# Two transformer layers on eight cores: early output weights, and a selected-groups chain in smaller pieces

### Which function is being tuned?

```python
# layer 1, attention: 16 heads of 64; W_out is what the code calls w_l1o
x = x + softmax(q @ k.T / 8) @ v @ W_out.T + b_out      # q, k, v from layernorm(x)
# layer 1, groups: what the code calls w_fs1, w_fq, w_fk, w_fv, w_fo
xn = layernorm(x)
groups = xn.reshape(b, s // 16, 16, d).mean(axis=2)     # 128 groups of 16 tokens
h = relu(groups @ Ws1 + bs1)
probs = softmax((h @ Ws2 + bs2)[..., 0])
top_idx = top_k(probs, 64)                              # 64 of the 128 groups
sel = groups[top_idx]
Q, K, V = sel @ Wq, sel @ Wk, sel @ Wv                  # 16 heads of 64
out_g = (softmax(Q @ K.T / 8) @ V) @ Wo
x = x + scatter(out_g)                                  # each selected group's row to its 16 tokens
```

### Which lines change?

The output weights of layer 1 have one semaphore per piece. Pieces 0 to 2 go to P4, where the projection weights were, each after the projection that read its place last; piece 3 goes to P0 + 6144, without waiting for the bound. The fills wait for pieces 0 to 2, the last two chunks for piece 3. A vector of 513 numbers moves from P4 to P3 + 12288. In the groups' chain, the transposition starts per half; ScalarE makes the bfloat16 copy of the groups; squares, norms and largest norms go by quarters among the products; the context products wait for one head pair's exponentials each; the inverse is exp(-ln z) on ScalarE, by halves, in place of VectorE's reciprocal; the output product goes by halves of its inner dimension; ScalarE rounds the result from PSUM, and VectorE forms the remainder from PSUM in one instruction.

```diff
# GpSimd, loads
+                else:
+                    po.wait_ge(self.t_fl[1], s, p1.groups[("q", hp, 3)])
+                    j = hp - 6
+                    po.dma(self.pl(P4 + j * 2048, 2048),
+                           self.d["w_l1o"][:, j * 2048:j * 2048 + 2048],
+                           self.d_w1o[j])
+                if hp == 6:
+                    po.wait_ge(self.t_fl[1], s, p1.groups[("v", 3, 14)])
+                    po.dma(self.pl(P4 + 4096, 2048),
+                           self.d["w_l1o"][:, 4096:6144], self.d_w1o[2])
...
-            po.wait_ge(self.t_fl[1], s, p1.groups[("nb", 7, 0)])
-            for at, w, ev in ((P0, "w_l1o", self.d_w1o),
-                              (P0 + 8192, "w_fq", self.d_fq)):
-                for j in range(4):
-                    if j:
-                        po.wait_ge(ev, s, j - 1)
...
+            po.dma(self.pl(P0 + 6144, 2048), self.d["w_l1o"][:, 6144:8192],
+                   self.d_w1o[3])
+            for j in range(4):
+                if j:
+                    po.wait_ge(self.d_fq, s, j - 1)
+                po.dma(self.pl(P0 + 8192 + j * 2048, 2048),
+                       self.d["w_fq"][:, j * 2048:j * 2048 + 2048], self.d_fq)
# TensorE, fills
-            pe.wait_ge(self.d_w0o if L == 0 else self.d_w1o, s, 0 if L == 0 else 3)
+            for ev in (self.d_w0o,) if L == 0 else self.d_w1o[0:3]:
+                pe.wait_ge(ev, s, 0)
# TensorE, groups
-        pe.wait_ge(self.f_g32, s, 0)
         for hh in range(2):
+            pe.wait_ge(self.f_g32, s, hh)
...
+        def norms(j):
+            pe.wait_ge(self.f_qkv, s, j)
+            pe.wait_ge(self.f_sq, s, j)
+            pe.go(pe.e.matmul(self.bank(j), self.ones, self.pl(sq + j * 512, 512),
+                              start=True, stop=True)).then_inc(self.f_n.sem)
...
+        product(0, 0)
+        product(0, 1)
+        norms(0)
+        product(1, 0)
+        norms(1)
+        product(1, 1)
+        norms(2)
+        values(0)
+        norms(3)
+        values(1)
+        pe.wait_ge(self.f_nv, s, 3)
...
-        pe.wait_ge(self.f_ex, s, 0)
         for pr in range(8):
+            pe.wait_ge(self.f_ex, s, pr)
...
-        ins.then_inc(self.f_cx.sem)
+            if pr % 4 == 3:
+                ins.then_inc(self.f_cx.sem)
...
-        for oh in range(2):
-            for c in range(8):
...
+        for half in range(2):
+            pe.wait_ge(self.f_ct, s, half)
+            for oh in range(2):
+                for c in range(4 * half, 4 * half + 4):
...
+                if half:
+                    ins.then_inc(self.f_o.sem)
# ScalarE
+        for hh in range(2):
+            ac.wait_ge(self.f_gtv, s, hh)
+            ac.go(ac.e.copy(self.pl(gtb + hh * 512, 512),
+                            self.plf(gt32 + hh * 1024, 512))).then_inc(self.f_gtb.sem)
...
+        for half in range(2):
+            z = self.plf(rz + half * 1024, 512)
+            ac.wait_ge(self.f_cx, s, half)
+            n = ac.own(ac.e.activation(z, self.bank(6 + half), AF.Ln, bias=0.0,
+                                       scale=1.0))
+            ac.after(n)
+            ac.go(ac.e.activation(z, z, AF.Exp, bias=0.0, scale=-1.0)
+                  ).then_inc(self.f_rz.sem)
         for oh in range(2):
-            ac.wait_ge(self.f_of, s, oh)
-            ac.go(ac.e.copy(self.pl(o2 + oh * 512, 512),
-                            self.plf(rz + oh * 1024, 512))).then_inc(self.f_hi.sem)
+            ac.wait_ge(self.f_o, s, oh)
+            ac.go(ac.e.activation(self.pl(o2 + oh * 512, 512), self.bank(oh),
+                                  AF.Identity, bias=0.0, scale=gt[:, 9:10])
+                  ).then_inc(self.f_hi.sem)
# VectorE
         for hh in range(2):
             dv.wait_ge(self.f_gt, s, hh)
             dv.go(dv.e.tensor_copy(self.plf(gt32 + hh * 1024, 512),
-                                   self.bank(6 + hh)))
-            dv.go(dv.e.tensor_copy(self.pl(gtb + hh * 512, 512),
                                    self.bank(6 + hh))).then_inc(self.f_gtv.sem)
...
-        dv.wait_ge(self.f_cx, s, 0)
-        n = dv.own(dv.e.reciprocal(rzf, self.ps[:, 6 * 512:8 * 512]))
-        dv.after(n)
-        dv.go(dv.e.tensor_tensor(self.pl(ctg, 1024), self.ps[:, 4 * 512:6 * 512], rzf,
-                                 ALU.mult)).then_inc(self.f_ct.sem)
+        for half in range(2):
+            dv.wait_ge(self.f_rz, s, half)
+            dv.go(dv.e.tensor_tensor(
+                self.pl(ctg + half * 512, 512), self.bank(4 + half),
+                self.plf(rz + half * 1024, 512), ALU.mult)).then_inc(self.f_ct.sem)
         for oh in range(2):
-            of = self.plf(rz + oh * 1024, 512)
-            dv.wait_ge(self.f_o, s, oh)
-            dv.go(dv.e.tensor_scalar(of, self.bank(oh), gt[:, 9:10], None, ALU.mult)
-                  ).then_inc(self.f_of.sem)
-            dv.wait_ge(self.f_of, s, oh)
             dv.wait_ge(self.f_hi, s, oh)
-            dv.go(dv.e.tensor_tensor(self.pl(o2 + 1024 + oh * 512, 512), of,
-                                     self.pl(o2 + oh * 512, 512), ALU.subtract)
-                  ).then_inc(self.f_lo.sem)
+            dv.go(dv.e.scalar_tensor_tensor(
+                self.pl(o2 + 1024 + oh * 512, 512), self.bank(oh), gt[:, 9:10],
+                self.pl(o2 + oh * 512, 512), ALU.mult, ALU.subtract)
+                ).then_inc(self.f_lo.sem)
```

More of the change, by code:

```diff
@@ L671, in events @@
         self.d_wv, self.d_bv = d("wv", 4), (d("bv_even", 2), d("bv_odd", 2))
-        self.d_w1o = d("w1o", 4)
+        self.d_w1o = [d(f"w1o_{j}") for j in range(4)]
         self.d_fq, self.d_fk, self.d_fv, self.d_fo = d("fq", 4), d("fk"), d("fv"), d("fo")
@@ L720, in events @@
         self.f_stat, self.f_rs = ev("f_stat", 16), ev("f_rs", 16)
-        self.f_wt, self.f_g, self.f_g32 = ev("f_x", 16), ev("f_groups", 16), ev("f_g32", 1)
-        self.f_gt, self.f_gtv = ev("f_gt", 2), ev("f_gtv", 2)
+        self.f_wt, self.f_g, self.f_g32 = ev("f_x", 16), ev("f_groups", 16), ev("f_g32", 2)
+        self.f_gt, self.f_gtv, self.f_gtb = ev("f_gt", 2), ev("f_gtv", 2), ev("f_gtb", 2)
         self.f_h, self.f_ss = ev("f_h", 1), ev("f_ss", 1)
@@ L726, in events @@
         self.f_v, self.f_vv = ev("f_v", 2), ev("f_v_out", 2)
-        self.f_sq, self.f_n, self.f_nv = ev("f_sq", 1), ev("f_n", 1), ev("f_nv", 1)
+        self.f_sq, self.f_n, self.f_nv = ev("f_sq", 4), ev("f_n", 4), ev("f_nv", 4)
         self.f_gv, self.f_gr, self.f_nb = ev("f_gv", 1), ev("f_gr", 1), ev("f_nb", 1)
-        self.f_sc, self.f_ex, self.f_cx = ev("f_sc", 1), ev("f_ex", 1), ev("f_cx", 1)
-        self.f_ct, self.f_o, self.f_of = ev("f_ct", 1), ev("f_o", 2), ev("f_of", 2)
+        self.f_sc, self.f_ex, self.f_cx = ev("f_sc", 1), ev("f_ex", 8), ev("f_cx", 2)
+        self.f_rz, self.f_ct, self.f_o = ev("f_rz", 2), ev("f_ct", 2), ev("f_o", 2)
         self.f_hi, self.f_lo = ev("f_hi", 2), ev("f_lo", 2)
@@ L845, in sp_program @@
             sp.dma(self.plf(P3 + 8192, 2048), self.d["w_fs1"], self.d_fs1)
-            sp.dma(self.plf(P4, 513),
+            sp.dma(self.plf(P3 + 12288, 513),
                    self.d["v_fr"][0].partition_broadcast(128), self.d_fvr)
@@ L1021, in fill_operands @@
             return self.pl(w, 128, p0, p1), self.pl(x, 256, p0, p1)
-        qc, wo = (P0, P2) if L == 0 else (P1, P0)
+        qc, wo = (P0, P2) if L == 0 else (P1, P4)
         return (self.pl(qc + c * 2048 + n * 128, 128, p0, p1),
@@ L1350, in pe_groups @@
                     pe.wait_ge(self.s_brow, 0, 0)
+                    pe.wait_ge(self.d_w1o[3], s, 0)
                     pe.wait_ge(self.t_cn[1], s, p1.block_no[(7, k // 4)])
@@ L1393, in pe_groups, with product, values @@
               ).then_inc(self.f_sb.sem)
[L1394 to L1400, removed]
-                    for c in range(8):
[L1402 to L1408, removed]
+        def product(i, hh):
+            w = (fq, fk)[i]
+            if i == 0:
+                pe.wait_ge(self.d_fq, s, 3)
+            else:
+                pe.wait_ge(self.f_woa, s, 31)
+                pe.wait_ge(self.d_fk, s, 0)
+            pe.wait_ge(self.f_gtb, s, 1)
+            for j in range(4):
+                pr = hh * 4 + j
+                for c in range(8):
+                    ins = pe.go(pe.e.matmul(
+                        self.bank(2 * i + hh, 128, j * 128),
+                        self.pl(w + c * 1024 + pr * 128, 128),
+                        self.pl(gtb + c * 128, 128),
+                        start=c == 0, stop=c == 7))
+            ins.then_inc(self.f_qk.sem)
+        def norms(j):
[3 more added lines that the diff above has]
+                              start=True, stop=True)).then_inc(self.f_n.sem)
+        def values(hh):
             pe.wait_ge(self.d_fv, s, 0)
+            pe.wait_ge(self.f_gtv, s, 1)
             for c in range(8):
@@ L1415, in pe_groups @@
             ins.then_inc(self.f_v.sem)
-        pe.wait_ge(self.f_qkv, s, 3)
[L1417 to L1423, removed]
```

(86 more changed lines are left out.)

### What does the profiler show before the change?

The page is one execution under the profiler, slowest core; times in us unless marked ns, Lnnn a source line. Parts: engine busy times, 40 slices in busy tenths (PEclk is TensorE's granted clock), DMA queues, the critical chain, the costliest instruction groups (busy, mean ns, idle before and its releaser), DMA issues.

```text
span 3436.5 us, 58152 instructions; the slowest of 8 cores (3401.1 to 3436.5 us)
## 1 busy us (share of the span) xinstructions
PE 3097.5 (90%) x24238; PEld 1412.1 (41%) x24380; DVE 1782.5 (52%) x3276; ACT 1914.3 (56%) x2327; POOL 56.6 (2%) x91
## 2 busy tenths in 40 slices
PE   5999879999989999979579998899999899997996
PEld 3333344444444444433233333444444444443333
DVE  6666595444643433326566656854456343332264
ACT  3999550000359999970159994500003799998701
POOL 0000000000000000000000000000000000000000
PEclk9999989999999999999789998999999999999877
DMA  7011124410001110033451111323100111111134
GB/s 159 24 33 33 23 43 75 69 25 1 1 18 26 35 34 23 19 61 78 144 131 28 32 30 39 55 52 62 25 1 1 21 33 28 34 23 37 39 68 129
DMA packets 80187, 153.79 MB, mean 45 GB/s; under 512 B 45330, under 2 KB 45458, under 8 KB 76084
## 3 DMA queue, kind: packets, MB, share of 16 engines
q0 software_dynamic: 10608, 78.80, 13.2%
q1 hardware_dynamic: 69316, 71.28, 7.0%
HBM read 209.94 MB, written 17.30 MB: 66 GB/s over the span
## 4 chain that ended last, share of the span: by engine, by line
PE 70%; DVE 12%; ACT 9%; DMA 4%; issue 4%; SPq 0%; DVEq 0%; ACTq 0%; POOLq 0%
PE ps L1279 22%; PE ps L1160 16%; PE ps L1100 11%; PE ps L1121 8%; ACT pool L1572 7%; PE ps L1069 4%; PE ps L1368 2%; PE ps L980 2%; DVE pool L1860 1%; DMA z<-pool 1%; DMA xres<-x 1%; DMA pool<-w_l1o 1%; ACT pool L1611 1%; DVE xres L1912 1%; DVE xres L2230 1%
## 5 line engine op out<-in xcount | busy, mean ns | idle before, releaser
L1572 ACT ACTIVATE pool<-ps,negc 128x1024 bf16<-128x1024 f32 (+3 forms) x1664 | 1612.7, 1094 | 110.5 <-PE ps L1121 92.4
L1160 PE MATMUL ps<-pool 64*128 64x512 bf16 (+2 forms) x6656 | 996.6, 368 | 32.1 <-DVE pool L1860 12.7
L1279 PE MATMUL ps<-pool 128*128 128x512 bf16 x3994 | 898.7, 382 | 18.0 <-DVE xres L2010 11.8
L1100 PE MATMUL ps<-pool 64*128 64x256 bf16 (+1 forms) x5312 | 639.9, 332 | 43.9 <-DMA pool<-w_l1o 35.6
L1121 PE MATMUL ps<-pool 64*128 64x512 bf16 (+3 forms) x3328 | 617.3, 369 | 37.8 <-ACT pool L1572 32.9
L1279 PEld LDWEIGHTS ps<-pool 128*128 128x128 bf16 x4096 | 396.1, 98 | 501.4 <-issue 23.0
L2010 DVE SCALAR_TENSOR_TENSOR xres<-ps,w,xres 128x512 f32<-128x512 f32 x512 | 378.7, 750 | 386.5 <-PE ps L1279 386.4
L1160 PEld LDWEIGHTS ps<-pool 64*128 64x128 bf16 x6656 | 307.7, 95 | 409.7 <-PE ps L1160 131.2
L1512 ACT ACTIVATE lnv<-mv,cst 128x2 f32<-128x2 f32 x48 | 14.4, 300 | 693.2 <-DVE mv L1715 693.2
L1100 PEld LDWEIGHTS ps<-pool 64*128 64x128 bf16 x5312 | 255.4, 95 | 278.1 <-issue 49.0
L1121 PEld LDWEIGHTS ps<-pool 64*128 64x128 bf16 x3328 | 162.0, 94 | 288.5 <-ACT pool L1572 193.9
(11 more groups left out here) (181 smaller groups left out, 1948.4 us busy)
## 6 DMA issues: line engine op xcount, KB each, us to landing
pool<-row_sums SPq DMA_DIRECT2D x256, 128.0 KB, 2.9
pool<-w_exp POOLq DMA_DIRECT2D x16, 2048.0 KB, 16.1
xres<-x SPq DMA_DIRECT2D x16, 1024.0 KB, 11.2
out<-xres SPq DMA_DIRECT2D x16, 1024.0 KB, 6.8
pool<-w_l1qk POOLq DMA_DIRECT2D x16, 512.0 KB, 5.6
pool<-w_l0o POOLq DMA_DIRECT2D x2, 2048.0 KB, 16.4
z<-pool SPq DMA_DIRECT2D x256, 2.0 KB, 1.8
pool<-w_l1v POOLq DMA_DIRECT2D x8, 512.0 KB, 5.6
```

Of the source, the lines that this page charges most:

```text
L1100: ins = pe.go(pe.e.matmul(out, lhsT, rhs, start=j % (2 * m) == 0, stop=j % (2 * m) == 2 * m - 1, tile_position=(64 * half, 0)))
L1160: ins = pe.go(pe.e.matmul(self.bank(4 + h, w, c0), self.pl(self.vbuf(pair) + kt * VT + (hp % 2) * 192 + h * 64, 128, 64 * q, 64 * q + 64), ...
L1279: ins = pe.go(pe.e.matmul(self.bank(b), self.pl(P1 + c * 2048 + t * 128, 128), self.pl(self.EXPERT_AT[ex] + c * 1024 + nh * 512, 512), sta ...
L1572: ac.go(ac.e.activation(at[:, :, c0:512], src, AF.Exp, bias=self.negc[:, hp % 2:hp % 2 + 1], scale=1.0)).then_inc(self.t_ex[L].sem)
```

### What were the times without the change?

| what | before |
|---|---|
| time, median of 6 runs | 3421.0 us (3415.58 to 3903.26) |
| profiled execution, its own time | 3438.01 us |
| its span, slowest core | 3436.5 us (cores 3401.1 to 3436.5) |
| granted TensorE clock, slowest core | 0.956 (cores 0.954 to 0.965) |
| TensorE busy | 3097.5 us (90%) |
| VectorE busy | 1782.5 us (52%) |
| ScalarE busy | 1914.3 us (56%) |
| chain that ended last | PE 70%, DVE 12%, ACT 9%, DMA 4%, issue 4% |

### What was expected?

The prediction took TensorE to set the time, busy for 3097.5 of 3436.5 us. It summed 3421 - 35 (output weights) - 25 (groups' chain) = 3361 us, with 3345 to 3384 at 8 in 10.

### Did it help?

The kernel now needs 1.7% less time.

| | before | after |
|---|---|---|
| time, median | 3418.18 us (10 runs) | 3359.09 us (5 runs) |
| ratio, 95% interval | | 0.9826 (0.9813 to 0.9839) |
| profiled execution, its own time | 3438.01 us | 3356.22 us |
| its span, slowest core | 3436.5 us | 3354.7 us |
| granted clock, cores 0 to 3 | 0.963 to 0.965 | 0.972 to 0.973 |

The kernel is 1.74% faster, 59.1 us by the medians.

What follows compares the result with a forecast made beforehand.

Steps and rivals of the forecast that it cites:

- comes off whole: Layer 1 output projection: TensorE's 35.6 us standing still for the weights, in two waits, disappears entirely; entered as 35 us.
- The order of the loads: Output weights: three pieces go early into buffers the projections have left; the fourth is needed only after the attention.
- The chain of the groups: Groups' chain, which nothing overlaps: shortens by 11.3 us per sequence, 23 for two, 29 at the fast clock; entered as 25.
- Handing on the halves singly ahead of the gate's product: Groups' chain: the 2.1 us wait before the gate's product and part of the subtraction ahead go, 1.8 us.
- Taking the norms among the other products: Groups' chain: norms taken during the other products remove the 2.4 us wait before the scores, 2.3 us.
- Exponentials to output product: Groups' chain: 16.5 us from exponentials through the first half of the output product become about 10.5, 6 us less.
- the end of the chain: Groups' chain: the 2.4 us wait at the end loses about 1.2, ScalarE rounding from PSUM, the remainder one instruction.
- ScalarE for the inverse: Groups' chain: the 6.57 us reciprocal gives way to four ScalarE passes of 0.6, less the half that is overlapped.
- The way it might have ended slower: Whole span: TensorE without rests is granted clock 0.93 instead of 0.956, giving 3448 us; slower had chance 0.03.

### Why the time came as predicted, though two of its terms did not

The main cause of the 59.1 us is two separate gains that add up: with the early weights alone the kernel takes 0.9912 of the time before (30 us), with the new groups' chain alone 0.992 (27 us), with both 0.9826. The forecast was 3361 us, as 35 us for the weights and 25 for the chain. The first was too large, the second too small, and that the errors cancelled was luck.

**TensorE's wait for the output weights "comes off whole": this step failed.** The wait did go, 36.0 us per core (mean of eight) to nothing. But TensorE's wait for the bound of the norms rose from 10.2 to 19.2 us, and with the early weights alone to 19.9. In VectorE's order the instructions that prepare the bound stand behind a reciprocal of row sums, which a 2 KB transfer fetches, and that transfer now shares its time with 512 KB weight loads. Before the last bound of the first sequence it took 1.7 to 1.8 us in the kernel before, 4.6 to 4.9 us with one early piece beside it (the last piece and the next matrix's loads held back), and 6.0 to 9.4 us with all of them. All of the rise stands ahead of the last two bounds of each sequence, where the early pieces are asked for: 0.1 us before, 9.4 after. The Trainium skill, "DMA: Bandwidth & Descriptors", section "Issuing engines are not separate DMA queues", says that transfers issued by different engines run on the same 16 DMA engines and interleave; the traces agree, as SyncE's 2 KB transfer lengthens under GpSimd's loads. The forecast looked at when each buffer comes free, and not at what else uses the DMA engines then.

Less the 9.0 us the wait is worth 27 us, while the stretches of cores 0 to 3 shrank by 28.4 us and the ratio gives 30. The difference was not isolated. The clock behind the stall does not explain it on core 0. In the kernel before (us, TensorE busy, clock, DMA share, GB/s; first the stall, then what follows):

```profile
1456.50:1473.60 17.10, 0.00 (x0) 0.60 0.57 92
1473.70:1476.80 3.10, 3.10 (x16) 0.50 0.47 65
1476.80:1500.00 23.20, 22.83 (x210) 1.00 0.52 96
```

and in the changed kernel, at the same place:

```profile
1456.00:1459.50 3.50, 3.37 (x18) 0.51 0.64 9
1459.50:1480.00 20.50, 18.56 (x166) 1.00 0.52 103
```

Both spend some 3 us of products at the lower level.

**The order of the loads: right.** Three pieces arrive before the first fill that wants them, and neither they nor the fourth have a row among TensorE's waits, where 36.0 us per core stood.

**The chain of the groups, forecast at 11.3 us per sequence and entered as 25 us in the sum: right in its mechanism, about 3 us per sequence too small in size.** It went from 49.5 and 49.6 us to 35.0 and 35.2 (cores 0 to 3), 14.4 each, and the last additions took another 0.7 us less. The sum had 25, a value between 23 at the slow clock for the output products and 29 at the fast, without a reason given; the measured 27 (the run) to 29.5 (the traces) is the upper end. By its terms (second sequence, core 0 before, core 6 after):

- Handing on the halves singly ahead of the gate's product: 1.8 us forecast, 1.8 measured.
- Taking the norms among the other products: 2.3 forecast, 1.8 measured.
- Exponentials to output product: forecast was 10.5 us from the first exponential to the *first half* of the result; the *whole* output product ended after 10.75 us. It was 19.5 us to that point before, so 8.7 us less. The 16 products took 0.36 us each, where I had put 0.43 for twelve, and hid the second half's inverse. With the end of the chain it was 7.2 us forecast and 9.4 measured; this is the largest mis-sized term.
- Not forecast: the gate's float32 product fell from 5.4 to 3.7 us with nothing changed in it. TensorE's idle time ahead of it is down from 2.1 to 0.8 us, and during the 16 products the granted clock was 0.68 before (second sequence, core 0) and is 1.00 now. With the weights' change alone it kept its 512 ns per product, and with the chain's alone it had 386, so the gain, 1.7 us per sequence, belongs to the chain. The clock of this stretch changes between its two levels before, 1.2 and 2.4 GHz, and stays at the upper one after. The Trainium skill, "TensorE: Matmul & The Clock Gate", section "What's actually happening", says that the engine's default is the throttled clock and activity releases it; the traces agree: 0.50 was granted while TensorE stood idle for the reciprocal.

**ScalarE for the inverse: small.** With VectorE's reciprocal put back, by halves, the chain grew by 1 us per sequence, 2 of some 29 us, and the time by an amount that its interval cannot tell from nothing. The last output products ran at the full clock in that run, at about 0.6 in the changed kernel; at an equal clock I estimate 2 us per sequence. From the first exponential to the end of the output product it was 19.5 us before, 12.0 with VectorE's reciprocal by halves and 10.75 with ScalarE. So the old 6.57 us in the chain were mostly the price of one undivided instruction that waited for all the exponentials and all the context products, and that all the output products waited for. A reciprocal of 512 columns takes 3.28 us, a product of the same shape 0.70. The Trainium skill, "VectorE: DVE Perf Modes", section "First, the fixed hardware budget", says that the reciprocal is an iterated division; the trace agrees with the slowness, and does not show its steps.

**The way it might have ended slower, less clock for a busier TensorE: it did not happen.** The mean granted clock rose, from 0.963 to 0.973 on cores 0 to 3. The rests that the change took away were themselves stretches of low clock: 0.50 in the 6.6 us of the old reciprocal.

### What carries over to other kernels?

When a load is moved earlier to take away a wait, look at which small transfers lie on the path in its new time, and which instructions stand behind them in their engine's order: here 2 KB beside 512 KB pieces took back 9 of 36 us. In a chain that passes from engine to engine, split each step before changing its engine: from the exponentials to the end of the output product the split and the overlap gave 7.5 us, the faster engine 1.25. And look at the clock of the products behind a rest of TensorE: here a rest 1.3 us shorter went with products that took 1.7 us less.

### What was not expected of the hardware?

- A rest of 2.1 us ahead of sixteen float32 products, against 0.8 us, goes with 512 instead of 386 ns for each (means over both sequences, core 0; 496 to 553 on cores 0 to 3 where the chain is the old one). The chain ahead of the rest changed with it, so the rest alone was not tried.
- A 2 KB transfer that takes 1.7 to 1.8 us with no load beside it (first sequence, second of two) took 4.6 to 4.9 us behind one 512 KB load issued 0.1 us earlier, and up to 9.4 us while three were in flight or being issued.
- After a stall of 17 us, with TensorE at the lower level of its clock for most of it, the products behind it ran at 0.50 for 3.1 us and at 1.00 from then on (core 0, first sequence).
